# Causal masks added by fp32r matmuls instead of bf16 ones, and an output bias added earlier, in an attention and mixture-of-experts block

## The diff under test

The identity, and the two triangular masks, are kept as fp32r tiles instead of bf16 copies, so the mask matmuls run in the type of the matmuls around them; the fp32 transposes read the same identity through a bitcast. `ones` and the loaded identity move into a scratch area. The output bias is spread by its matmul and added to x before the heads instead of after them, in another PSUM tile.

```diff
--- before.py
+++ after.py
@@ -210,11 +210,9 @@
         prob_lo = sb("prob_lo", [P, 8, TB], F16)
         vscale = sb("vscale", [P, 4], F32)
         att = sb("att", [P, 2, NT, DH], F32)
-        eye = sb("eye", [P, P], F32)
-        eye16 = sb("eye16", [P, P], BF16)
-        maskq = sb("maskq", [P, P], BF16)
-        maskk = sb("maskk", [P, P], BF16)
-        ones = sb("ones", [P, P], F32)
+        eyer = sb("eyer", [P, P], F32R)
+        maskq = sb("maskq", [P, P], F32R)
+        maskk = sb("maskk", [P, P], F32R)
         eps = sb("eps", [P, 1], F32)
         mxp = sb("mxp", [P, NT, NB], F32)
         mx = sb("mx", [P, NT], F32)
@@ -241,6 +239,8 @@
         stage = qk_parts[1][:].rearrange("p a b -> p (a b)").bitcast(F32)
         short = prob_hi[:, 4:8, :].rearrange("p a b -> p (a b)").bitcast(F32)
         gtmp = short[:, 0:2 * D].rearrange("p (a b) -> p a b", b=D)
+        ones = short[:, 4 * D:4 * D + P]
+        eye, eye_f = eyer[:].bitcast(F32), short[:, 5 * D:5 * D + P]
         masks = short[:, 2 * P:4 * P].rearrange("p (a b) -> p a b", b=P)
         wo_f = prob[:, 2:4, :].rearrange("p a b -> p (a b)")
         w_mod = prob[:, 0:2, :].rearrange("p a b -> p (a b)")[:, 0:6 * D]
@@ -388,7 +388,7 @@
 
         setup_loads = [
             (xt[:], x.rearrange("(n p) d -> p n d", p=P)), (ccol[:, 0:1], c_col), (w_mod, wmod),
-            (eye[:], consts[:, 0, :]), (masks, consts[:, 1:3, :]), (wv_f, wv), (wo_f, wout), (bvc[:], bv), (brow[:, 0, :], bout),
+            (eye_f, consts[:, 0, :]), (masks, consts[:, 1:3, :]), (wv_f, wv), (wo_f, wout), (bvc[:], bv), (brow[:, 0, :], bout),
             (bqk_sb[:], bqk), (wg_sb[:], wg), (bg_sb[:, 0:1], bg), (b1_sb[:], b1), (b2_sb[:], b2)]
         table_loads = [(stage[:, T:2 * T], ext.rearrange("h s r t -> (h s r) t")), (cs[:], cossin)]
 
@@ -405,7 +405,7 @@
                 if name:
                     mark[name] = n[0]
 
-            link(dve.memset(ones[:], 1.0))
+            link(dve.memset(ones, 1.0))
             link(dve.memset(eps[:], EPS))
             link(dve.memset(mxp[:], -3.0e38))
             link(dve.memset(v16[:], 1.0))
@@ -413,7 +413,7 @@
 
                 link(dve.memset(Kx[64:96, par, :].bitcast(F32), 1.0), "ones")
             dve.wait_ge(s_ld, 16 * len(setup_loads))
-            link(dve.tensor_copy(eye16[:], eye[:]))
+            link(dve.tensor_copy(eyer[:], eye_f))
             link(dve.tensor_copy(maskq[:], masks[:, 0, :]))
             link(dve.tensor_copy(maskk[:], masks[:, 1, :]))
 
@@ -421,7 +421,7 @@
             link(dve.tensor_scalar(ccol[:, 2:3], ccol[:, 1:2], 1.0, None, ALU.add))
             link(dve.reciprocal(ccol[:, 3:4], ccol[:, 2:3]))
             link(dve.tensor_tensor(ccol[:, 1:2], ccol[:, 0:1], ccol[:, 3:4], ALU.mult))
-            link(dve.tensor_scalar(gtmp[:, 0, :], ones[:], ccol[:, 1:2], None, ALU.mult), "silu")
+            link(dve.tensor_scalar(gtmp[:, 0, :], ones, ccol[:, 1:2], None, ALU.mult), "silu")
 
             for t in range(NT):
                 dve.bn_stats(stats[:, t, :], xt[:, t, :]).then_inc(s_v0, 1)
@@ -470,7 +470,7 @@
             link(dve.tensor_scalar(ccol[:, 3:4], modc[:, 0:1], -1.0, None, ALU.mult))
             link(dve.tensor_tensor(ccol[:, 3:4], modc[:, 0:1], ccol[:, 3:4], ALU.max))
             link(dve.scalar_tensor_tensor(bound, bound, math.sqrt(D), ccol[:, 3:4], ALU.mult, ALU.add))
-            link(dve.tensor_scalar(gtmp[:, 0, :], ones[:], bound, None, ALU.mult))
+            link(dve.tensor_scalar(gtmp[:, 0, :], ones, bound, None, ALU.mult))
             link(dve.scalar_tensor_tensor(wv_abs, wv_f, -1.0, wv_f, ALU.mult, ALU.max), "bound")
             dve.wait_ge(s_p0, 6)
             link(dve.tensor_reduce(vscale[:, 0:1], psM[:].rearrange("p a b -> p (a b)"), AX.X, ALU.max))
@@ -596,11 +596,11 @@
                     if t - 4 in FIRST_PROJ_AT[g]:
                         low_block(Head(0, g), FIRST_PROJ_AT[g].index(t - 4))
 
+            dve.wait_ge(s_bias, 1)
+            dve.tensor_tensor(xt[:], xt[:], psS[:, 0, 0:D].unsqueeze(1).to_broadcast([P, NT, D]),
+                              ALU.add).then_inc(s_x2, 1)
+
             slots(slot)
-
-            dve.wait_ge(s_bias, 1)
-            dve.tensor_tensor(xt[:], xt[:], psJ[:, 1, 0:D].unsqueeze(1).to_broadcast([P, NT, D]),
-                              ALU.add).then_inc(s_x2, 1)
 
             def attention_low(n):
                 dve.wait_ge(s_ah, n + 1)
@@ -896,7 +896,7 @@
                 for t in range(TPB * b, TPB * (b + 1)):
                     pe.wait_ge(s_v0, mark["xn", t])
                     mm = pe.transpose(psS[:, b % 2, (t % TPB) * P:(t % TPB + 1) * P],
-                                      qk[:, t * P:(t + 1) * P], eye[:])
+                                      qk[:, t * P:(t + 1) * P], eye)
                 mm.then_inc(s_p0, 1)
 
             pe.wait_ge(s_v0, mark["bound"])
@@ -943,13 +943,13 @@
                     first = False
                 for qt, k0, w, col, diagonal in MAXES[m]:
                     if diagonal:
-                        mm = pe.matmul(ring(k)[:, col + w - P:col + w], eye16[:], maskq[:], start=False, stop=True,
+                        mm = pe.matmul(ring(k)[:, col + w - P:col + w], eyer[:], maskq[:], start=False, stop=True,
                                        skip_group_check=True)
                 mm.then_inc(s_mm, 1)
 
             def turn_maxima(g, k):
                 wait(pe, s_m, g.count(1, 1))
-                pe.transpose(ring(k)[0:NT, 0:P], mx[:], eye[:]).then_inc(s_mt, 1)
+                pe.transpose(ring(k)[0:NT, 0:P], mx[:], eye).then_inc(s_mt, 1)
 
             def score(h, p, placing_next=False):
                 if p == 0:
@@ -975,7 +975,7 @@
                     bank = psA[:, 2 * (p % 2) + j % 2, :]
                     for kt, q0, w, col in STRIPS[j][1]:
                         if kt >= TPB * STRIPS[j][0]:
-                            mm = pe.matmul(bank[:, col:col + P], eye16[:], maskk[:], start=False, stop=True,
+                            mm = pe.matmul(bank[:, col:col + P], eyer[:], maskk[:], start=False, stop=True,
                                            skip_group_check=True)
                 mm.then_inc(s_sc, 1)
 
@@ -1033,6 +1033,7 @@
 
 
             pe.wait_ge(s_v0, mark["wol"])
+            pe.matmul(psS[:, 0, 0:D], ones[0:1, :], brow[:, 1, :], start=True, stop=True).then_inc(s_bias, 1)
             for t in range(NT):
                 if t >= 2:
                     pe.wait_ge(s_vcopy_a, t - 1)
@@ -1054,14 +1055,12 @@
                             project(Head(0, g), 2 * b + half, psJ[:, half, :])
             pe.wait_ge(s_vcopy_a, NT)
             pe.wait_ge(s_vcopy_v, NT)
-            pe.wait_ge(s_v0, mark["brow"])
+            pe.wait_ge(s_x2, 1)
 
             slots(slot)
             pe.wait_ge(s_exp, ALL["exp"])
             pe.wait_ge(s_att, ALL["att"])
             pe.wait_ge(s_neg, ALL["neg"])
-
-            pe.matmul(psJ[:, 1, 0:D], ones[0:1, :], brow[:, 1, :], start=True, stop=True).then_inc(s_bias, 1)
 
             def turn_unit(n):
                 b, c = n // CH, n % CH
@@ -1073,7 +1072,7 @@
                     pe.wait_ge(s_al, n - 3)
                 for t in range(TPB):
                     mm = pe.transpose(unit_bank(n)[:, t * P:(t + 1) * P],
-                                      rows[(TPB * b + t) % (2 * TPB)][:, c * P:(c + 1) * P], eye[:])
+                                      rows[(TPB * b + t) % (2 * TPB)][:, c * P:(c + 1) * P], eye)
                 mm.then_inc(s_atT, 1)
 
             def project_unit(n):
@@ -1092,7 +1091,7 @@
                 if b:
                     pe.wait_ge(s_x2, 1 + XS * (b - 1) + 1)
                 for t in range(TPB):
-                    mm = pe.transpose(psJ[:, 0, t * P:(t + 1) * P], yT[b % 2][:, t * P:(t + 1) * P], eye[:])
+                    mm = pe.transpose(psJ[:, 0, t * P:(t + 1) * P], yT[b % 2][:, t * P:(t + 1) * P], eye)
                 mm.then_inc(s_back, 1)
 
             def turn_norm(b):
@@ -1100,7 +1099,7 @@
                 if b:
                     pe.wait_ge(s_ez, b)
                 for t in range(TPB):
-                    mm = pe.transpose(psJ[:, 1, t * P:(t + 1) * P], xn2[b % 2][:, t * P:(t + 1) * P], eye[:])
+                    mm = pe.transpose(psJ[:, 1, t * P:(t + 1) * P], xn2[b % 2][:, t * P:(t + 1) * P], eye)
                 mm.then_inc(s_xT, 1)
 
             def route(b):
@@ -1155,7 +1154,7 @@
                 else:
                     pe.wait_ge(s_ez, NB)
                 for t in range(TPB):
-                    mm = pe.transpose(psJ[:, 1, t * P:(t + 1) * P], gacc[:, t * P:(t + 1) * P], eye[:])
+                    mm = pe.transpose(psJ[:, 1, t * P:(t + 1) * P], gacc[:, t * P:(t + 1) * P], eye)
                 mm.then_inc(s_yt, 1)
 
             for n in range(TURN_LEAD):
```

## The computation

```python
q = q * cos + rotate_half(q) * sin            # 16 heads of 64
k = k * cos + rotate_half(k) * sin
scores = einsum('bhqd,bhkd->bhqk', q, k) / sqrt(f)       # f = 192
scores = scores + alibi                        # slope * min(kpos - qpos, 0) * 8
scores = where(tril(ones(s, s)) == 0, -1e9, scores)      # causal
weights = softmax(scores)
attn = einsum('bhqk,bhkd->bhqd', weights, v)
return einsum('bshd,hdm->bsm', attn, w_out) + b_out
...
x = x + ga * attention(h)
x = x + gb * experts(layernorm(x) * (1 + cb) + sb)
```

## Where the time went without the edit

| | |
|---|---|
| device time, median of 3 runs | 1247.33 us (1233.04 to 1247.76) |
| time of the profiled execution | 1235.31 us, its span 1233.5 us |
| TensorE (PE) busy | 1084.8 us, 88% |
| weight loads (PEld) busy | 864.2 us, 70% |
| vector (DVE) / scalar (ACT) / GpSimd (POOL) busy | 868.5 / 775.6 / 694.7 us |
| mean granted TensorE clock | 0.935 |
| between 130 and 970 us: PE waits for ACT's exponentials | 24.7 us in 38 waits |

### Its profile

The page is one execution under the profiler, slowest core; times in us unless marked ns, Lnnn a source line. Parts: engine busy times, 40 slices in busy tenths (PEclk is TensorE's granted clock), DMA queues, the critical chain, the costliest instruction groups (busy, mean ns, idle before and its releaser), DMA issues. The chain is left out here.

```text
span 1233.5 us, 26674 instructions
## 1 busy us (share of the span) xinstructions
PE 1084.8 (88%) x10564; PEld 864.2 (70%) x10564; DVE 868.5 (70%) x1528; ACT 775.6 (63%) x964; POOL 694.7 (56%) x576
## 2 busy tenths in 40 slices
PE   1465789999999999999999999999998597999997
PEld 1344468777787877878777777787786475777775
DVE  6555667778766788767887878768671365788787
ACT  1223047667565776757767767567778375778775
POOL 0011058788777887878888888778788920000000
PEclk9888579899888999989999999899999798999999
DMA  6043660624607064270642724607352456040200
GB/s 233 3 150 119 126 126 9 137 58 88 138 7 145 15 131 100 47 144 19 127 104 43 144 57 89 136 10 140 79 131 87 154 173 103 1 77 20 58 10 9
DMA packets 125919, 109.51 MB, mean 89 GB/s; under 512 B 103097, under 2 KB 107714, under 8 KB 118882
## 3 DMA queue, kind: packets, MB, share of 16 engines
q1 hardware_dynamic: 125794, 107.80, 39.0%
HBM read 38.38 MB, written 18.94 MB: 46 GB/s over the span
## 5 line engine op out<-in xcount | busy, mean ns | idle before, releaser
L375 POOL TENSOR_TENSOR prob_lo<-prob,prob_hi 128x512 f16<-128x512 f32 (+1 forms) x480 | 553.1, 1172 | 108.8 <-ACT prob L752 104.0
L523 DVE TENSOR_REDUCE mxp<-psB 128x1 f32<-128x512 f32 (+3 forms) x640 | 348.6, 604 | 119.1 <-PE psB L946 64.2
L751 ACT ACTIVATE prob_hi<-psA 128x1024 f16<-128x1024 f32 (+1 forms) x288 | 280.7, 975 | 163.4 <-PE psA L972 98.6
L752 ACT ACTIVATE prob<-psA 128x1024 f32<-128x1024 f32 (+1 forms) x288 | 279.8, 972 | 0.0
L969 PE MATMUL psA<-Qx,Kx 69*128 69x512 f32 (+3 forms) x640 | 246.9, 390 | 24.8 <-ACT prob L752 24.7
L999 PE MATMUL psB<-v,prob_hi 128*128 128x65 f16 x2176 | 239.3, 196 | 14.9 <-issue 13.7
L999 PEld LDWEIGHTS psB<-v,prob_hi 128*128 128x128 f16 x2176 | 205.0, 98 | 62.0 <-issue 51.1
L1001 PE MATMUL psB<-v,prob_hi 128*128 128x64 f16 x2176 | 238.2, 198 | 0.0
L1003 PE MATMUL psB<-v,prob_lo 128*128 128x65 f16 x2176 | 236.9, 194 | 0.0
L972 PE MATMUL psA<-Ql,Kl 128*128 128x512 f32 (+3 forms) x640 | 235.1, 377 | 0.0
L941 PE MATMUL psB<-Kx,Qx 68*128 68x512 f32 (+3 forms) x640 | 215.1, 438 | 15.0 <-DMA Qx<-qk_parts 15.0
(11 more groups left out here) (179 smaller groups left out, 1538.3 us busy)
## 6 DMA issues: line engine op xcount, KB each, us to landing
Kl<-qk_parts SPq DMA_DIRECT2D x32, 512.0 KB, 9.7
Ql<-qk_parts SPq DMA_DIRECT2D x32, 512.0 KB, 9.8
Kx<-qk_parts SPq DMA_DIRECT2D x16, 512.0 KB
Qx<-qk_parts SPq DMA_DIRECT2D x16, 512.0 KB
v<-v_scratch SPq DMA_DIRECT2D x32, 256.0 KB, 5.8
att_scratch<-att SPq DMA_DIRECT2D x16, 512.0 KB, 7.7
v_scratch<-prob_hi SPq DMA_DIRECT2D x16, 256.0 KB, 2.1
v_scratch<-prob_lo SPq DMA_DIRECT2D x16, 256.0 KB, 2.3
```

Of the source, the lines that this page charges most:

```text
L375: engine.tensor_tensor(strip(prob_lo, h, j), prob[:, j % 4, c0:c1], strip(prob_hi, h, j), ALU.subtract).then_inc(s_pl[LOW_BY[j]], 1)
L523: red = dve.tensor_reduce(mxp[:, qt, k0 // TB:k0 // TB + 1], ring(k)[:, col:col + w], AX.X, ALU.max)
L751: act.activation(prob_hi[:, 2 * n:2 * n + 2, :].rearrange("p a b -> p (a b)")[:, c0:c1], scores, ACT.Exp)
L752: act.activation(prob[:, 2 * (p % 2):2 * (p % 2) + 2, :].rearrange("p a b -> p (a b)")[:, c0:c1], scores, ACT.Exp).then_inc(s_exp, 1)
```

## On the chip

Change in run time: +6.1%.

The changed kernel took 1319.05 us (median of 4 runs, 1316.51 to 1325.50) beside 1247.55 us for the kernel before on the same chip: a ratio of 1.061, 95% interval 1.052 to 1.070, slower. Its profiled execution has a span of 1314.7 us, 81.2 more than before, and a mean granted TensorE clock of 0.880 instead of 0.935.

What follows compares the result with a forecast made beforehand. TensorE was taken to bound the kernel between about 130 and 965 us; plus 5 us on the maxima and plus 8 on the scores gave plus 13, counted as plus 9: 1255 us, 8 times in 10 between 1236 and 1269.

Steps and rivals of the forecast that it cites:

- the returns to fp32r alone: On TensorE: masks of the same type keep 0.06 us, weight load hidden; only 14 us of returns counts, giving 1234 us.
- 13 us more work on TensorE: Mask matmuls in the heads: plus 5 us on the maxima side and plus 8 us on the score side.
- the discount: Some of the plus 13 us falls into TensorE's waits for the exponentials, so plus 9 is counted.
- plus 8 us of work on the scores: Score side: groups of three masks lose 0.10 to 0.15 us, four a head; the type change before fp16 value matmuls stays.
- plus 5 on the maxima: Maxima side: 160 returns give back 14 us; 256 masks cost plus 15, waits of 64 short matmuls plus 4.
- the upper end of the forecast: Score side: each group of three masks was to lose 0.10 to 0.15 us.
- come down by 0.09 us: Maxima side: first fp32r matmul behind masks takes 0.32 us, next ones 0.23; 160 returns at 0.09 give back 14 us.
- each mask was priced at 0.06 us more: Maxima side: 256 masks go from 0.06 to 0.12 us, plus 15 us.
- The bias: The 2.29 us add, moved ahead of the heads from 10.49 us of vector-engine idle time, saves and costs nothing.

## Afterwards

### Why the prediction was wrong

**The main cause.** The kernel lost 72 us (1319.05 against 1247.55), and most of it is TensorE's clock. In each head TensorE is idle twice, 1.13 us for the exponentials and 1.05 us ahead of the first value matmuls, 2.2 us in less than 4. In some heads the clock falls there to 1.2 GHz and stays low for 10 to 17 us of busy work; such a head takes 54 to 58 us instead of 50. The kernel before had that in 5 heads of its profiled execution, the changed one in 12 in a row: 64.8 of the 81.2 us between the two spans. When four matmuls whose output nobody reads were put in each of the two idle places, the changed kernel took 1223.4 us with no low stretch in any head behind the first, and the kernel before, treated alike, 1209.5 us. Between these two are 13.9 us, the masks' direct price. Filling the idle places was worth 96 us in the changed kernel and 37 in the kernel before; the difference of 59 us is the clock's part of the 72, the 13.9 the rest.

**The step that failed** is one that the prediction put at nothing without a reason: that the heads would run at the clock they had before. It added microseconds of work at full clock to the time before, and that time held five low stretches; the sum is right only if their number stays. It rose to twelve, worth 64.8 us. The profile before had the warning. Its heads came in three lengths, 49.6, 54.2 and 57.0 us, for the same instructions, and its runs spread from 1233 to 1249 us. The way out that the prediction named, a faster kernel by the returns to fp32r alone, did not come, and its range had no room for a clock that moved.

**The direct price was forecast too low.** The prediction forecast 13 us more work on TensorE, four of which were to fall into its waits for the exponentials, so plus 9. Measured with the clock out of the way the price is 13.9 us. That the 13 comes near it is luck: TensorE was busy 1.00 us longer in a full-clock head, 16 us in all, and 0.14 us a head, about 2.2 in all, went into idle time. So the work was undersized by 3 us, and the discount was too large by nearly half.

**The parts of the direct price.** The prediction put plus 8 us of work on the scores and plus 5 on the maxima. With fp32r masks on the score side alone TensorE was busy 0.56 us longer in a full-clock head, with both 1.00, so the work was 9 and 7. The mechanism held on the score side: three masks in a row went from 0.18 to 0.33 us, the 0.15 that was the upper end of the forecast, and the load of a mask's weights went from 98 ns in bf16 to 192 ns in fp32r (medians). By the Trainium skill, "TensorE: Matmul & The Clock Gate", section "Weight-path perf modes — Fast Weight Load (FWL) and DoubleRow", a load of 128 weights is made in the fast way only if their type is not fp32. The trace fits that if fp32r counts as fp32: it shows the two durations, not the mode. On the maxima side two terms were off and in part made up for each other. The first fp32r matmul behind a mask was to come down by 0.09 us and went only from 0.32 to 0.28. And each mask was priced at 0.06 us more, but a single one behind a long matmul went only from 0.04 to 0.06.

**The waits.** All of the 0.14 us comes with the score masks. A third, short wait for the exponentials, 0.17 us a head in the kernel before, is gone in the changed one and in the one with fp32r score masks alone; the wait of 1.13 us didn't shrink in either.

**The bias was right.** Its 2.29 us add was said to stand in idle time and to cost and save nothing. With the bias move alone the kernel took 0.996 of the time of before (interval 0.992 to 0.999), and the wait for the attention rows behind the heads is as long as it was, 13.3 us against 13.4.

**Why in every head.** The two idle times are nearly the same in all kernels with nothing filled in (1.12 to 1.16 and 0.98 to 1.08 us wherever both stand), so what differs is where they fall for the clock's monitor. The Trainium skill, "TensorE: Matmul & The Clock Gate", section "What's actually happening", says that the monitor's window is free-running. The traces bear that out: the same idle places left the clock alone in nine heads of the kernel before and not in five, and in these five the fall stands anywhere from 2.7 to 4.1 us behind the start of the first idle time. They also show a repetition. In the changed kernel the falls came 58.0 us apart, eleven times in a row; with fp32r score masks alone 54.6 us apart, ten times. A low stretch makes its head longer, and if that length brings the next head's idle places to the same point for the monitor, the next one falls too. In the changed kernel the delay went from 2.7 to 3.1 us over the first three falls and stayed between 3.1 and 3.3 for the other nine; with fp32r score masks alone it stayed at 3.8 for eleven heads. That reading fits all the rows, but no run tested it by itself.

**Type or place.** The type of the masks isn't needed: with no fp32r mask, but each bf16 score mask added twice, the clock fell in twelve heads in a row as well, and the kernel took 1300.4 us. The length of a full-clock head isn't enough: with each bf16 maxima mask added twice it was 50.4 us, as in the changed kernel, but the clock fell in six heads only, and the kernel took 1251 us in the profiled execution and up to 1300 in others. There the falls repeated while the clock stayed low for 17.1 us, and stopped when it was back after 6.8. What brings it back sooner in one head than in another these runs don't show, so place within the head or type may have a share of its own.

### What to carry to other kernels

Price a change on TensorE in two steps: the work at full clock, and then whether its idle places still fall as they did. If stages that run the same instructions show several lengths, and the granted clock goes with them, the time isn't a sum of work, and half a microsecond a stage can cost fifty in all (0.60 us more a head, 53 us more for the kernel, with the score masks doubled); here filling 2.2 us of idle a head was worth 96 us in one kernel and 37 in the other. And a small matmul in fp32r between fp32r ones isn't cheaper than one in bf16: it avoids a change of type, but its weight load is twice as long, 192 ns against 98 here, and three in a row took 0.33 us instead of 0.18.

### What was not expected of the hardware

- Two idle times of 1.1 us, about a microsecond of work apart, were all that stood ahead of the falls of the clock to half. It then mostly took 10.2 or 17.1 us of nearly unbroken work to return; with the maxima masks doubled it was back after 3.4 us once and after 6.8 twice.
- The falls repeated from head to head, at a spacing that held to 0.1 us over twelve heads, with a constant length of low stretch (17.1 us) in one kernel, another (10.2, in eleven heads of twelve) in a second, and the two nearly in turn in a third.
- Throwaway matmuls made a kernel faster: eight a head, 0.97 of the time of the kernel before and 0.93 of that of the changed one (1223.37 / 1319.05).
